# Attention of layer 1: scores and maxima in 32-row tiles, exponentials over two banks, no masked keys

## Chip, cores, metric

One Trainium2 chip, one program on 8 cores (two dies of four). The time is device microseconds of the slowest core. The cores don't talk to each other; each handles 512 query tokens of one batch element.

## What is computed

Two transformer layers with adaptive layer norm over x of shape (4, 1024, 128). Layer 0 has causal attention with 16 heads of 64 and a gated MLP of 8 experts; layer 1 has this attention and then a shared and 8 routed experts. Only layer 1's attention is touched:

```
q, k, v = h @ Wq + bq, h @ Wk + bk, h @ Wv + bv      # 128 channels = 16 heads of 8
q, k = rotary(q), rotary(k)
probs = softmax(q k^T / sqrt(8))                      # 1024 keys, no mask
ctx = probs v;   x = x + ga * ctx
```

## The kernel before

A core runs its stages one after the other, each a block of per-engine instruction streams in a hand-written order with semaphores between them: setup, attention 0, layer norm, experts 0, layer norm 3, `project1` (q, k, v of layer 1), `attention1`, layer norm 4, experts 1, store.

`attention1` (L1813) treats the 16 heads as four quads (`QUADS`) of four heads, for 512 queries (`CHUNK`) and 1024 keys (`SEQ`, eight tiles of 128). A head has 8 channels. The spread jobs (`xq`, `xk`) multiply q and k, kept as a high and a low half in f16, by selector matrices. The result has 32 rows per head: high, low and high copies of the channels, so that one product of 32 rows gives a score in nearly full precision, and one row more (`key_pad`) that takes the negated maximum of the query. All four heads of a quad stand in the 128 rows of `xq[g]` and `xk`.

To separate the heads, VectorE multiplies `xk` by a 0/1 column for each head (L2083) and writes four tiles `xk_head[g][j]` that are zero outside the head's 32 rows. Every matmul then has all 128 rows.

For a quad there are two passes. The maxima pass (jobs `("max", j, k)`, L1903) multiplies a tile of 128 queries by 1024 keys, two matmuls into a `wide` tile of two PSUM banks, and VectorE reduces the 1024 columns (L2094). When all 16 maxima are there, VectorE writes `minus_max` (L2105), and a shift job spreads the queries again and adds `minus_max` through an identity matmul (L1917) to give `xq_shift`. The score pass (L1948) multiplies 128 keys by 512 shifted queries, into a ring of three banks (`SCORE_RING`); ScalarE takes the exponential, head by head, into `probs` (L1973); and `pv` (L1927) multiplies values, padded to 32 columns a head, by the probabilities in f32, the four heads in four column tiles of the array. One column of the values holds a constant, which gives the sums.

The order comes from `slot_jobs1`. There are seven slots, g = -2 to 4, of eight steps (a step is a key tile). In slot g quad g's scores run (0 to 3), two maxima jobs per step of quad g + 1, and the spreads of quad g + 2; the masks come in step 5 and the shift job last. So the spreads of quads 0 and 1 and the maxima of quad 0 run before any score. The close (L1910, then L2055 to L2070) places contexts and sums and normalises. GpSimd copies the values of a quad (L2042), and splits the MLP weights of the next stage into halves (L2026 to L2032), three of 18 parts in a slot; SP's queue loads them into a ring of three.

## Time and profile before

| | |
|---|---|
| median of 3 runs | 1365.41 us (1364.68 to 1365.97) |
| profiled execution | 1365.65 us |
| its span, slowest core (core 3) | 1363.8 us |
| spans of the 8 cores | 1348.1 to 1363.8 us |
| TensorE, VectorE, ScalarE, GpSimd busy | 91%, 71%, 53%, 59% |
| `attention1` on core 3 | 1147.0 to 1291.3 us |

The span runs from the first to the last instruction of a core. Matmul durations overlap, so TensorE can show nearly all of a stretch busy and yet take more work; what one matmul adds is the distance between two starts.

### The profile page before, as it was taken

The page shows a single profiled execution, that of the slowest core. Times are in us where ns is not written, and L with a number is a line of the kernel's source. Part 1 is how long each engine was busy: PE and PEld are TensorE (multiplying, and loading weights), DVE is VectorE, ACT ScalarE, POOL GpSimd, SP SyncE. Part 2 cuts the span into 40 slices and gives each one's busy share as a digit, 9 for nine tenths or more (in the row PEclk, how much of TensorE's full clock was granted, in tenths as well). Part 3 has the DMA queues.
Part 4 walks back from the last instruction along what each step waited for, and adds up shares of the span by engine and source line. Part 5 has one row for each costly group of instructions (what it writes and reads, how often), then busy time and mean ns, then how long its engine had stood idle before and what let it go on. Part 6 is the DMA issues. An engine that isn't in the chain of part 4 may idle for free. (4 is left out here: it accounts for less than half of the span.)

```text
span 1363.8 us, 25410 instructions; the slowest of 8 cores (1348.1 to 1363.8 us)
## 1 busy us (share of the span) xinstructions
PE 1243.5 (91%) x9706; PEld 527.1 (39%) x9706; DVE 965.1 (71%) x2208; ACT 729.6 (53%) x1028; POOL 798.9 (59%) x573
## 2 busy tenths in 40 slices
PE   2499999999999999999999999999889985799787
PEld 2244444444444444444444444444344421122133
DVE  3757777787778787788777788767258787777145
ACT  2165555555555554555545554455267642376576
POOL 1455777667675577655667556665447643846166
PEclk9899999999999999999999999999968876799989
DMA  7000000000000000000000000000000002110000
GB/s 227 25 9 9 9 9 16 10 9 9 9 17 9 9 1 1 2 1 1 2 1 1 1 2 1 2 2 1 1 1 1 1 23 78 55 31 24 1 1 8
DMA packets 11371, 21.20 MB, mean 16 GB/s; under 512 B 1116, under 2 KB 5468, under 8 KB 10996
## 3 DMA queue, kind: packets, MB, share of 16 engines
q1 hardware_dynamic: 7092, 17.49, 4.1%
q10 hardware_dynamic: 4160, 2.10, 0.6%
q8 instruction: 78, 1.28, 0.4%
q14 instruction: 41, 0.34, 0.1%
HBM read 19.32 MB, written 0.26 MB: 14 GB/s over the span
## 5 line engine op out<-in xcount | busy, mean ns | idle before, releaser
L1218 POOL TENSOR_TENSOR total<-total,probs 128x1024 f32<-128x1024 f32 (+2 forms) x320 | 545.8, 1706 | 335.2 <-PE o L987 315.5
L1097 ACT ACTIVATE probs<-pair_banks 128x1024 f32<-128x1024 f32 (+2 forms) x320 | 240.1, 769 | 301.0 <-PE pair_banks L977 161.5
L1268 DVE CUSTOM_DVE_ANT_0 masked<-pair_banks,consts_sb 128x384 bf16<-128x384 f32 (+3 forms) x512 | 222.8, 486 | 31.9 <-PE pair_banks L1016 28.4
L987 PE MATMUL o<-probs,values 128*64 128x512 f32 (+3 forms) x1280 | 242.4, 482 | 0.4 <-ACT probs L1097 0.4
L1271 DVE TENSOR_REDUCE maxima<-pair_banks 128x2 f32<-128x1024 f32 x128 | 156.8, 1226 | 20.8 <-PE pair_banks L1016 14.2
L1597 POOL TENSOR_TENSOR hidden_low<-active,hidden_high 128x512 f16<-128x512 f32 x100 | 116.8, 1172 | 49.8 <-ACT hidden_high L1575 47.2
L1016 PE MATMUL pair_banks<-k_high,q_high 64*128 64x512 f16 (+3 forms) x768 | 128.2, 331 | 7.3 <-DVE maxima L1268 2.7
L961 PE MATMUL pair_banks<-q_high,k_high 64*128 64x512 f16 (+3 forms) x768 | 126.9, 327 | 4.0 <-ACT probs L1097 3.4
L963 PE MATMUL pair_banks<-q_high,k_low 64*128 64x512 f16 (+3 forms) x768 | 125.2, 323 | 0.0
L965 PE MATMUL pair_banks<-q_low,k_high 64*128 64x512 f16 (+3 forms) x768 | 125.2, 323 | 0.0
L977 PE MATMUL pair_banks<-shift,shift_rows 64*128 64x512 f16 (+3 forms) x768 | 125.2, 323 | 0.0
L987 PEld LDWEIGHTS o<-probs,values 128*64 128x64 f32 x1280 | 69.6, 135 | 102.9 <-issue 100.9
L1343 DVE SCALAR_TENSOR_TENSOR xT<-pair_banks,mod,xT 128x1024 f32<-128x1024 f32 x32 | 41.1, 1284 | 83.9 <-PE pair_banks L1060 83.9
L2094 DVE TENSOR_REDUCE quad_maxima<-wide 128x1 f32<-128x1024 f32 x64 | 75.8, 1219 | 24.8 <-PE wide L1903 24.8
L1583 ACT ACTIVATE active<-hidden,cols 128x512 f32<-128x512 f32 x100 | 68.8, 689 | 37.4 <-PE hidden L1509 35.2
L1016 PEld LDWEIGHTS pair_banks<-k_high,q_high 64*128 64x128 f16 x768 | 37.1, 93 | 112.3 <-issue 44.0
L1973 ACT ACTIVATE probs<-scores 128x512 f32<-128x512 f32 x128 | 69.0, 600 | 21.6 <-PE scores L1948 21.1
L1097 ACT ACTIVATE total<-pair_banks 128x1024 f32<-128x1024 f32 x64 | 62.0, 1021 | 28.6 <-PE pair_banks L977 28.6
L961 PEld LDWEIGHTS pair_banks<-q_high,k_high 64*128 64x128 f16 x768 | 37.3, 94 | 99.0 <-DVEq L1260 31.6
L1256 DVE SCALAR_TENSOR_TENSOR q_low<-pair_banks,bqk,q_high 128x1024 f16<-128x1024 f32 x32 | 41.1, 1284 | 46.9 <-ACT q_high L1109 46.9
L1060 PE MATMUL pair_banks<-normed,w_out 128*128 128x512 f32 x128 | 62.8, 614 | 3.2 <-ACT values L1129 2.6
L1292 DVE RECIPROCAL compact<-sums_turned 32x16 f32<-32x16 f32 x256 | 62.6, 245 | 4.1
(316 smaller groups left out, 2508.8 us busy)
## 6 DMA issues: line engine op xcount, KB each, us to landing
w_raw<-in_w SPq DMA_DIRECT2D x16, 256.0 KB, 2.7
mlp_raw<-in_up SPq DMA_DIRECT2D x9, 256.0 KB, 2.8
mlp_raw<-in_down SPq DMA_DIRECT2D x9, 256.0 KB, 2.7
xT<-in_xT SPq DMA_DIRECT2D x1, 2048.0 KB, 18.0
tokens<-in_L_attn_x ACTq DMA_DIRECT2D x3, 512.0 KB, 28.0
w_qkv_raw<-in_w_qkv SPq DMA_DIRECT2D x3, 512.0 KB, 15.0
rope_sb<-in_rope SPq DMA_DIRECT2D x1, 1536.0 KB, 8.4
wmod<-in_wmod SPq DMA_DIRECT2D x1, 768.0 KB, 9.8
```

The source lines that it names most:

```text
L961: pe.matmul(out[:, s, 0:n], k_high[par][rows, keys], q_high[par][rows, here], start=True, stop=False)
L963: pe.matmul(out[:, s, 0:n], k_low[par][rows, keys], q_high[par][rows, here], start=False, stop=False)
L965: pe.matmul(out[:, s, 0:n], k_high[par][rows, keys], q_low[par][rows, here], start=False, stop=False)
L977: pe.matmul(out[:, s, 0:n], chip.shift_rows[rows, :], shift[par][rows, here], start=False, stop=True).then_inc(score_ready, 1)
L987: pe.matmul(o_psum[DH0 * s:DH0 * (s + 1), c, q0 - c * CHUNK:q0 - c * CHUNK + n], v[i % 2][:, j, s, :], probs_of(i, u)[:, s, :], start=(j = ...
L1016: first, ins = (pe.matmul(out[:, s, 0:n], q_high[par][rows, k * P:(k + 1) * P], k_high[par][rows, c * CHUNK:c * CHUNK + n], start=True, st ...
L1097: nc.scalar.activation(probs_of(i, u), src[:, :, 0:unit(u)[3]], ACT.Exp, scale=SCALE).then_inc(probs_ready, 1)
L1218: nc.gpsimd.tensor_tensor(acc, acc, probs_of(i, u), ALU.add).then_inc(added, 1)
L1268: nc.vector.tensor_tensor_reduce(masked[turn.bank][:, s, 0:n], src[:, s, 0:n], const(chip, "mask_strip")[:, CHUNK - n:], 1.0, LOWEST, ALU. ...
L1271: nc.vector.tensor_reduce(maxima[:, :, c, k:k + 1].rearrange("p s k -> p (s k)"), src[:], AX_X, ALU.max).then_inc(free, 1)
L1597: nc.gpsimd.tensor_tensor(low[t % RING][:], active[t % RING][:], high[t % RING][:], ALU.subtract).then_inc(low_ready, 1)
L2094: nc.vector.tensor_reduce(maxima[:, j, k:k + 1], wide[job.bank][:], AX_X, ALU.max).then_inc(wide_free[job.bank], 1)
```

## The change

Scores and maxima no longer use masked keys. `xk[g]` is kept for each quad, and a head's 32 rows of it and of `xq` or `xq_shift` are multiplied in a 32-row tile of the array (`tile_position=(32 * j, 0)`). The `xk_head` tiles, L2083 and its semaphore are gone.

PSUM is divided anew: `scores` is two tiles of two banks, one for heads 0 and 1, one for 2 and 3; `small` is a ring of three single banks for maxima, spreads and shifts; one bank for the context. A maxima job is one matmul and one reduce over 512 keys, so there are 32 per quad in place of 16, and a fold `top` joins the two halves. An exponential covers two heads (1024 columns), two per step. `probs` has three buffers for two.

The order is one list of steps from -9 to 32. Four maxima jobs come in each step from -9 to 22, for heads 2, 3, 0, 1, between the score halves of heads 0, 1 and 2, 3, so that they lead the scores by nine steps; spreads of quad 0 come first of all, those of later quads three to one steps ahead of their maxima; the shift job of a quad comes one step before its scores. In each step before 0 TensorE also makes one matmul whose result nobody reads (`KEEP_WARM1`). VectorE, not ScalarE, copies the contexts. The close is the same but writes to `scores[0]`. GpSimd fills four value tiles at the start, and then does all 18 MLP parts in a row.

```diff
-MAX_JOBS = [("max", j, k) for j in range(4) for k in range(QUERY_TILES)]
-SHIFT_STEP, SPREAD_STEP, MASK_STEP, CLOSE_STEP = STEPS1 - 1, 2, 5, 0
...
+LEAD = 1
+PROBS1_RING = 3
+KEEP_WARM1 = 1
+SMALL_BANKS = 3
+FIRST_STEP = -(STEPS1 + LEAD)
+
+
+def spread_steps(g):
+
+    jobs = (("xq", g), ("xk", g, 0), ("xk", g, 1))
+    if g == 0:
+        return [(FIRST_STEP, x) for x in jobs]
+    return [(STEPS1 * g - STEPS1 - LEAD - 3 + n, x) for n, x in enumerate(jobs)]
+
+
+def small_jobs1():
+
+
+    for t in range(FIRST_STEP, QUADS * STEPS1 + 1):
+        jobs = [x for g in range(QUADS) for step, x in spread_steps(g) if step == t]
+        m = t - FIRST_STEP
+        if m < QUADS * STEPS1:
+            jobs += [("max", m // STEPS1, j, m % STEPS1 // OWN_CHUNKS, m % OWN_CHUNKS) for j in (2, 3, 0, 1)]
+        if t % STEPS1 == STEPS1 - LEAD and 0 <= t // STEPS1 + 1 < QUADS:
+            jobs.append(("shift", t // STEPS1 + 1))
+        for x in jobs:
+        steps[t] = jobs
     return steps, number
...
-        xk_head = [[sb(f"xk{g}_head{j}", [P, SEQ], F16) for j in range(4)] for g in range(2)]
-        xk_head += [[sb(f"xk{g}_head{j}", [P, SEQ], F16) for j in range(4)] for g in range(2, QUADS)]
-        values = [sb(f"values{v}", [P, SEQ // P, 4, 32], F32) for v in range(2)]
-        probs = [[sb(f"probs1_{v}{j}", [P, CHUNK], F32) for j in range(4)] for v in range(2)]
+        values = [sb(f"values{g}", [P, SEQ // P, 4, 32], F32) for g in range(QUADS)]
+        probs = [sb(f"probs1_{v}", [P, 4, CHUNK], F32) for v in range(PROBS1_RING)]
         context = [sb(f"context{g}", [P, CHUNK], F32) for g in range(QUADS)]
+        maxima = [sb(f"quad_maxima{v}", [P, 4, QUERY_TILES, OWN_CHUNKS], F32) for v in range(2)]
+        top = sb("quad_top", [P, 4, QUERY_TILES], F32)
-        wide = [ctx.enter_context(nc.psum_tensor(f"wide{k}", [P, SEQ], F32)) for k in range(2)]
-        scores = [ctx.enter_context(nc.psum_tensor(f"scores1_{k}", [P, CHUNK], F32)) for k in range(SCORE_RING)]
+        scores = [ctx.enter_context(nc.psum_tensor(f"scores1_{k}", [P, 2, CHUNK], F32)) for k in range(2)]
+        small = [ctx.enter_context(nc.psum_tensor(f"small1_{k}", [P, CHUNK], F32)) for k in range(SMALL_BANKS)]
...
+            def run_job(x):
+                n = number[x]
+                out = small[n % SMALL_BANKS]
+
+                pe.wait_ge(small_free[n % SMALL_BANKS], n // SMALL_BANKS)
...
                 elif x[0] == "max":
-                    _, j, k = x
+                    _, g, j, k, c = x
-                        pe.wait_ge(xk_ready, 4 * (g + 1) + j + 1)
-                    for c in range(2):
-                        ins = pe.matmul(out[:, c * CHUNK:(c + 1) * CHUNK], xq[ng][:, k * P:(k + 1) * P],
-                                        xk_head[ng][j][:, c * CHUNK:(c + 1) * CHUNK], start=True, stop=True)
+                    ins = pe.matmul(out[:], xq[g][ROWS1[j], k * P:(k + 1) * P], xk[g][ROWS1[j], c * CHUNK:(c + 1) * CHUNK],
+                                    start=True, stop=True, tile_position=(32 * j, 0))
                 else:
 
+                    pe.wait_ge(minus_ready, x[1] + 1)
...
+            def score(t, half):
+                g, u = divmod(t, STEPS1)
+                if t >= 1:
+
+                    pe.wait_ge(probs_ready, 2 * (t - 1) + half + 1)
+                if u == 0 and half == 0:
+
+                    pe.wait_ge(shift_ready, g + 1)
+                for s in range(2):
+                    j = 2 * half + s
+                    pe.matmul(scores[half][:, s, :], xk[g][ROWS1[j], u * P:(u + 1) * P], xq_shift[g % 2][ROWS1[j], :],
+                              start=True, stop=True, tile_position=(32 * j, 0)).then_inc(score_ready, 1)
+
+            def pv(t):
+                g, u = divmod(t, STEPS1)
+                if u == 0:
+
+                    pe.wait_ge(values_ready, g + 1)
+                    if g >= 1:
+
+                        pe.wait_ge(o_taken, g)
+
+                pe.wait_ge(probs_ready, 2 * (t + 1))
                 for j in range(4):
-                    pe.matmul(o_psum[32 * j:32 * j + 32, :], values[g % 2][:, u, j, :], probs[u % 2][j][:],
+                    pe.matmul(o_psum[32 * j:32 * j + 32, :], values[g][:, u, j, :], probs[t % PROBS1_RING][:, j, :],
                               start=(u == 0), stop=(u == STEPS1 - 1), tile_position=(0, 32 * j)).then_inc(pv_done, 1)
...
-                for u in range(STEPS1):
-                    for j in range(4 if attend else 0):
-                        n = UNITS1 * g + 4 * u + j
-                        if n >= SCORE_RING:
-
-                            pe.wait_ge(probs_ready, n - SCORE_RING + 1)
-                        pe.matmul(scores[n % SCORE_RING][:], xk_head[g][j][:, u * P:(u + 1) * P], xq_shift[g % 2][:], start=True, stop=True).then_inc(score_ready, 1)
-                        if j == 0:
-                            jobs(steps[u][0:1])
-                        elif j == 2:
-                            jobs(steps[u][1:-1])
-                        elif j == 1 and u > 0:
-                            pv(u - 1, g)
-                    if attend and u == STEPS1 - 1:
-                        pv(u, g)
-                    jobs(steps[u][1:][-1:] if attend else steps[u])
...
+            for t in range(FIRST_STEP, QUADS * STEPS1 + 1):
+                maxima_jobs = [x for x in steps[t] if x[0] == "max"]
+                for x in steps[t]:
+                    if x[0] in ("xq", "xk"):
+                        run_job(x)
+                if t < 0:
+                    for _ in range(KEEP_WARM1):
+                        pe.matmul(scores[1][:, 1, :], q_sel[:, 0:P], chip.q1[0][:, 0:CHUNK], start=True, stop=True)
+                if attending(t):
+                    score(t, 0)
+                for x in maxima_jobs[0:2]:
+                    run_job(x)
+                if attending(t):
+                    score(t, 1)
+                for x in maxima_jobs[2:4]:
+                    run_job(x)
+                for x in steps[t]:
+                    if x[0] == "shift":
+                        run_job(x)
+                if attending(t - 1):
+                    pv(t - 1)
+
+            pe.wait_ge(o_taken, QUADS)
+            for n, name in enumerate(("place_ctx", "place_sum")):
+                for q in range(QUADS):
+                    ins = pe.matmul(scores[0][32 * q:32 * q + 32, n, :], const(chip, name), context[q][:], start=True, stop=True,
+                                    tile_position=(0, 32 * q))
+            ins.then_inc(closed, 1)
...
+            def take(x):
+                n = number[x]
+                src, free = small[n % SMALL_BANKS], small_free[n % SMALL_BANKS]
+
+                act.wait_ge(job_ready, n + 1)
+                if x[0] == "xk":
...
+                    nc.scalar.activation(xk[g][:, c * CHUNK:(c + 1) * CHUNK], src[:], ACT.Identity, bias=const(chip, "key_pad")).then_inc(free, 1)
+                else:
+                    nc.scalar.copy((xq[x[1]] if x[0] == "xq" else xq_shift[x[1] % 2])[:], src[:]).then_inc(free, 1)
+
+                act.wait_ge(free, n // SMALL_BANKS + 1)
+                act.sem_inc(shift_ready if x[0] == "shift" else spread_ready, 1)
+
+            for t in range(FIRST_STEP, QUADS * STEPS1):
+                for x in steps[t]:
+                    if x[0] in ("xq", "xk"):
+                        take(x)
+                for half in range(2 if attending(t) else 0):
+                    if half == 0 and t >= PROBS1_RING:
+
+                        act.wait_ge(pv_done, 4 * (t - PROBS1_RING + 1))
+
+                    act.wait_ge(score_ready, 2 * (2 * t + half + 1))
+                    nc.scalar.activation(probs[t % PROBS1_RING][:, 2 * half:2 * half + 2, :], scores[half][:], ACT.Exp, scale=SCALE)\
+                        .then_inc(probs_ready, 1)
+                for x in steps[t]:
+                    if x[0] == "shift":
+                        take(x)
...
         def _(pool):
-            for v in range(2):
-                ins = nc.gpsimd.memset(values[v][:], 0.0).then_inc(pads_clear, 1)
+            for g in range(QUADS):
+                ins = nc.gpsimd.memset(values[g][:], 0.0).then_inc(pads_clear, 1)
...
+            pool.wait_ge(pads_clear, QUADS + 1)
+            for g in range(QUADS):
+                nc.gpsimd.memset(values[g][:, :, :, DH1:DH1 + 1], WS)
+                src = chip.v1[:, :, 32 * g:32 * g + 32].rearrange("p k (j d) -> p k j d", j=4)
+                nc.gpsimd.tensor_copy(values[g][:, :, :, 0:DH1], src).then_inc(values_ready, 1)
...
-                    pool.wait_ge(job_ready, Job1(first, 0).done)
-                    src = chip.v1[:, :, 32 * ng:32 * ng + 32].rearrange("p k (j d) -> p k j d", j=4)
-                    nc.gpsimd.tensor_copy(values[par][:, :, :, 0:DH1], src).then_inc(values_ready, 1)
-                for n in range((g + 2) * MLP_PARTS // (QUADS + 2), min((g + 3) * MLP_PARTS // (QUADS + 2), MLP_PARTS)):
-                    split_mlp(n)
...
-                        job = Job1(first, number[("xk",)])
-
-                        dve.wait_ge(wide_free[job.bank], job.before + 1)
-                        for j in range(4):
-                            nc.vector.tensor_scalar(xk_head[g + 2][j][:], xk[g % 2][:], const(chip, "head_rows")[:, j:j + 1], None,
-                                                    ALU.mult).then_inc(xk_ready, 1)
...
-                        nc.vector.tensor_reduce(maxima[:, j, k:k + 1], wide[job.bank][:], AX_X, ALU.max).then_inc(wide_free[job.bank], 1)
+            for t in range(FIRST_STEP, QUADS * STEPS1 + 1):
+                for x in steps[t]:
+                    if x[0] != "max":
+                        continue
+                    _, g, j, k, c = x
+                    n = number[x]
+                    bank = n % SMALL_BANKS
+
+                    dve.wait_ge(job_ready, n + 1)
+                    nc.vector.tensor_reduce(maxima[g % 2][:, j, k, c:c + 1], small[bank][:], AX_X, ALU.max).then_inc(small_free[bank], 1)
+                    if x == ("max", g, 1, QUERY_TILES - 1, OWN_CHUNKS - 1):
+                        for y in range(n - SMALL_BANKS + 1, n + 1):
+
+                            dve.wait_ge(small_free[y % SMALL_BANKS], y // SMALL_BANKS + 1)
+                        nc.vector.tensor_tensor(top[:], maxima[g % 2][:, :, :, 0], maxima[g % 2][:, :, :, 1], ALU.max).then_inc(top_ready, 1)
+
+                        dve.wait_ge(top_ready, g + 1)
+
+                        dve.wait_ge(pads_clear, QUADS + 1)
+                        out = minus_max[:].rearrange("p k (j r) -> p j k r", j=4)[:, :, :, 3 * DH1:3 * DH1 + 1]
+                        nc.vector.tensor_scalar(out, top[:].unsqueeze(3), -1.0 / SH, None, ALU.mult).then_inc(minus_ready, 1)
+                if t >= STEPS1 and t % STEPS1 == 0:
+                    g = t // STEPS1 - 1
+
+                    dve.wait_ge(pv_done, 4 * STEPS1 * (g + 1))
+                    nc.vector.tensor_copy(context[g][:], o_psum[:]).then_inc(o_taken, 1)
...
+            dve.wait_ge(closed, 1)
+            nc.vector.transpose(turned[:], scores[0][:, 1, :]).then_inc(sums_turned, 1)
...
```

## Rows read from the trace of the kernel before

**Rows 1.** The page: busy tenths and granted clock in 40 slices of the span.
```profile
PE   2499999999999999999999999999889985799787
...
PEclk9899999999999999999999999999968876799989
```

**Rows 2.** Stretches of attention 1: busy us per engine, clock, DMA share, GB/s.
```profile
1147.00:1153.40 6.40, 4.36 (x10) 1.16 (x10) 2.46 (x4) 1.70 (x2) 5.88 (x8) 0.50 0.37 123
1153.40:1177.50 24.10, 14.77 (x35) 2.34 (x34) 22.07 (x22) 1.70 (x2) 22.43 (x17) 0.64 0.19 54
...
1209.35:1237.88 28.53, 26.32 (x141) 7.77 (x141) 20.72 (x21) 20.04 (x36) 12.80 (x10) 1.00 0.10 28
...
1263.17:1285.03 21.86, 19.44 (x96) 4.89 (x96) 0.00 (x0) 17.01 (x33) 2.21 (x2) 1.00 0.00 1
```

The five figures with counts are TensorE's matmuls, its weight loads, VectorE, ScalarE and GpSimd.

**Rows 3.** Groups by line in attention 1: busy us, mean ns, idle before.
```profile
L2094 DVE TENSOR_REDUCE quad_maxima<-wide 128x1 f32<-128x1024 f32 x64 | 75.8, 1219 | 24.8 <-PE wide L1903 24.8
...
L2029 POOL TENSOR_SCALAR mlp_raw<-mlp_raw 128x512 f32<-128x512 f32 x18 | 27.1, 1507 | 1.5
...
L2083 DVE TENSOR_SCALAR xk_head<-xk,consts_sb 128x1024 f16<-128x1024 f16 x16 | 9.1, 629 | 4.5 <-ACT xk L1985 4.5
```

**Rows 4.** Timeline of the stage's start: start us, duration us, engine, line.
```profile
1147.85 1.91 PE L1888 MATMUL wide<-k,selectors_sb 128*128 128x512 f16 x4
...
1149.80 1.11 ACT L1985 ACTIVATE xk<-wide,consts_sb 128x1024 f16<-128x1024 f32 x1 [1.12 <-PE wide L1888]
...
1153.41 7.05 DVE L2094 TENSOR_REDUCE quad_maxima<-wide 128x1 f32<-128x1024 f32 x6
```

**Rows 5.** Timeline inside two slots: value matmuls, scores, maxima and reduces.
```profile
1203.73 0.38 PE L1948 MATMUL scores<-xq_shift,xk_head 128*128 128x512 f16 x1
...
1204.04 1.07 PE L1927 MATMUL quad_context<-probs,values 128*32 128x512 f32 x8
...
1205.04 0.39 PE L1948 MATMUL scores<-xq_shift,xk_head 128*128 128x512 f16 x1
...
1205.26 0.59 PE L1903 MATMUL wide<-xk_head,xq 128*128 128x512 f16 x2
...
1205.89 1.22 DVE L2094 TENSOR_REDUCE quad_maxima<-wide 128x1 f32<-128x1024 f32 x1 [0.26 <-PE wide L1903]
...
1227.71 3.48 DVE L2094 TENSOR_REDUCE quad_maxima<-wide 128x1 f32<-128x1024 f32 x3
...
1228.99 0.60 PE L1903 MATMUL wide<-xk_head,xq 128*128 128x512 f16 x2 [0.99 <-DVE quad_maxima L2094]
```

**Rows 6.** Timeline from the last maximum of quad 1 to its first score.
```profile
1207.21 0.20 DVE L2105 TENSOR_SCALAR quad_minus_max<-quad_maxima 128x16 f16<-128x16 f32 x1
...
1209.35 0.39 PE L1948 MATMUL scores<-xq_shift,xk_head 128*128 128x512 f16 x1 [0.72 <-ACTq L1990]
```

**Rows 7.** Layer 0's attention: timeline near 500 us, then groups by form.
```profile
500.20 0.38 PE L965 MATMUL pair_banks<-q_low,k_high 64*128 64x512 f16 x2
...
500.41 0.38 PE L977 MATMUL pair_banks<-shift,shift_rows 64*128 64x512 f16 x2
...
501.80 2.89 ACT L1097 ACTIVATE probs<-pair_banks 128x1024 f32<-128x1024 f32 x3
...
L1097 ACT ACTIVATE probs<-pair_banks 128x1024 f32<-128x1024 f32 x128 | 125.3, 1025 | 31.9 <-PE pair_banks L977 31.9
...
L1328 DVE TENSOR_REDUCE mean<-pair_banks 128x4 f32<-128x512 f32 x6 | 4.1, 689 | 7.3 <-PE pair_banks L1039 7.3
```

**Rows 8.** Timeline of the closing: last context copy, first transpose.
```profile
1285.03 0.59 ACT L1994 COPY context<-quad_context 128x512 f32<-128x512 f32 x1 [1.14 <-PE quad_context L1927]
...
1287.74 0.72 DVE L2055 STREAM_TRANSPOSE batch_turned<-wide 128x512 f32<-128x512 f32 x1 [26.50 <-PE wide L1910]
```

**Rows 9.** Stretches while quad 0's maxima are taken, columns as in rows 2.
```profile
1166.00:1168.00 2.00, 1.14 (x4) 0.15 (x4) 2.00 (x2) 0.00 (x0) 1.88 (x2) 1.00 0.00 0
1168.00:1170.00 2.00, 0.00 (x0) 0.00 (x0) 2.00 (x4) 0.00 (x0) 1.87 (x2) 0.72 0.39 107
```

More of the change, by code:

```diff
@@ L1815, in attention1 @@
     SCALE = 1.0 / (float(np.sqrt(DH1)) * WS * WS)
-    UNITS1 = 4 * STEPS1
-    SCORE_RING = 3
+    ROWS1 = [slice(32 * j, 32 * (j + 1)) for j in range(4)]
     with ExitStack() as ctx:
@@ L1870, in whole, with attending, spread @@
-        def whole(run, slot):
-            first = 0
-            for g in range(-2, QUADS + 1):
-                has = (0 <= g + 1 < QUADS, 0 <= g + 1 < QUADS, 0 <= g + 2 < QUADS, g == QUADS)
-                slot(g, first, has, 0 <= g < QUADS)
-                first += len(slot_jobs1(*has)[1])
+        def attending(t):
+            return 0 <= t < QUADS * STEPS1
         @block.tensor
         def _(pe):
-            def run_job(x, job, g):
-                out = wide[job.bank]
-                ng = g + {"shift": 1, "max": 1, "xq": 2, "xk": 2, "close": 0}[x[0]]
-                pe.wait_ge(wide_free[job.bank], job.before)
-                def spread(c, sel, x, last):
-                    o = out[:, c * CHUNK:(c + 1) * CHUNK]
-                    for half in range(2):
-                        ins = pe.matmul(o, sel[:, (2 * ng + half) * P:(2 * ng + half + 1) * P], x[half][:, c * CHUNK:(c + 1) * CHUNK],
-                                        start=(half == 0), stop=(half == 1 and last))
-                    return ins
+            def spread(out, sel, x, g, c, last):
+                for half in range(2):
+                    ins = pe.matmul(out[:], sel[:, (2 * g + half) * P:(2 * g + half + 1) * P], x[half][:, c * CHUNK:(c + 1) * CHUNK],
+                                    start=(half == 0), stop=(half == 1 and last))
+                return ins
+            def run_job(x):
+                n = number[x]
+                out = small[n % SMALL_BANKS]
+                pe.wait_ge(small_free[n % SMALL_BANKS], n // SMALL_BANKS)
@@ L1902, in run_job @@
[L1902 to L1915 removed]
+                        pe.wait_ge(spread_ready, spreads.index(("xk", g, c)) + 1)
@@ L1998, in _, with load @@
         @block.sync
         def _(sp):
-            for n in range(MLP_PARTS):
+            def load(n):
                 if n >= MLP_RING:
```

155 lines of the change are left out of this document (27 added, 128 removed).

## The prediction

> **What bounds the kernel now.** I read the strip of 40 slices first [rows 1]: TensorE is at nine tenths until slice 33, and only behind it do digits fall and the granted clock dip. The change touches one stage in that part, attention 1. The table of stretches cuts the stage at its own events [rows 2]: 6.4 us until VectorE's first maximum, 24.1 us in which quad 0's maxima are taken and nothing else is wanted, three slots of about 28 us (one is left out) in which scores of a quad and maxima of the next run together, 21.86 us for the last quad's scores alone, and the closing. No engine is full in a slot: in the second one TensorE shows 26.32 of 28.53 us, but its rows overlap, VectorE 20.72, ScalarE 20.04. The groups of the stage [rows 3] say what VectorE does: 64 maxima passes over 1024 columns, 75.8 us, after 24.8 us of waiting for TensorE, and 16 passes that write masked keys, 9.1 us. The order written out by hand chains the engines: a slot step takes 28.53 / 8 = 3.6 us, though its four exponentials (0.6 each) and its two reduces (1.22 each) would each take under 2.5.
>
> **The part up to the first maximum.** Now: selector matmuls, a 1.11 us copy of both key halves, masking, four cold matmuls; the first reduce starts at 1153.41, 6.4 us after the stage's start at 1147.0 [rows 4]. After: the first key half leaves TensorE at 1147.85 + 0.43 + 0.63 = 1148.9 (four cold selector matmuls take 1.91 us, so 0.43 from start to start [rows 4]); its copy is half of one that takes 1.11 us, I take 0.7; with the semaphore it is there at about 1149.7. The idle matmul ends its issue by then; the first row-tile matmul starts at 1150.1 and takes 0.6 cold. First reduce at 1150.8. Masking is gone from this path and from every later quad.
>
> **The maxima.** 128 reduces of 512 columns replace 64 of 1024. Layer 0 has a reduce over 128x512 out of the same kind of buffer: 0.689 us against 1.219 [rows 3, 7]. Six 1024-column ones in a row take 7.05 us [rows 4], 1.175 each, so 0.044 of the duration is hidden when they queue. Bounds: 0.645 if the ring of three banks always holds the next one (82.6 us for 128), 0.689 if it never quite does (88.2 us). I take the middle, 0.667: 85.4 us, or 2.67 per step of four. So splitting costs VectorE 85.4 - 75.2 = 10.2 us of work, and dropping the masks returns 9.1: its work is level. What can be won is its idle time.
>
> **Does TensorE keep up?** A loop that VectorE must wait for in a steady step is: a reduce frees the bank, matmul (0.06, as 1227.71 + 1.22 stands against 1228.99), the last maximum's matmul until the value matmuls start (0.31), those until the next matmul (1.00), a matmul's 0.38, its hand-over of 0.04, and one reduce of 0.69 [rows 5]: 2.48 us. That is below 2.67, so VectorE sets the step, with 0.2 to spare. It needs the row tiles to run together: the next step's score pair (rows 0 to 63) and its first maximum (rows 64 to 95) must start at once. Layer 0 shows two 64-row tiles doing so, a pair each 0.21 us [rows 7]. Four 32-row tiles are shown nowhere here. TensorE's order also puts maxima behind a wait for the exponentials of the step before. Three ScalarE passes of 1024 columns take 2.89 us [rows 7]; with 1.025 for one alone that is (2.89 - 1.025) / 2 = 0.93 each, 1.87 per step against 2.67, so this wait has usually ended. Between four passes of 512 and two of 1024 little changes for ScalarE's work; the merged pass only comes later, and the third buffer of probabilities covers it.
>
> **Bubbles.** Each of nine spread jobs (quads 1 to 3; three of them in the prologue) puts a bank in the ring that ScalarE must free and 0.43 us of selector matmuls (0.85 cold) in front of the maxima. From the loop above, the next maximum is ready about 0.45 us late, cold 0.8: 6 x 0.45 + 3 x 0.8 = 5.1 us. If the ring hides them, nothing. The shift jobs: now the chain from minus_max to the next score takes 2.14 us (1207.21 to 1209.35 [rows 6]), and the same is needed after. It now lies one step ahead of the quad, where VectorE has two banks of maxima to reduce meanwhile, 1.3 us, so 0.9 remains for two of them, 1.65 for the cold one of quad 0: 3.5 us. VectorE also gets a fold of the two chunks' maxima (0.2, as the 0.20 us pass behind it [rows 6]), 4 x 0.45 = 1.8 us for both, and the context copies: two fall among maxima, 0.69 each as the 512-column pass, 1.4 us.
>
> Quad 3's minus_max is then ready at 1150.8 + 85.4 + 5.1 + 3.5 + 1.8 + 1.4 = 1248.0. The shift adds 2.14 - 0.20 = 1.9: last slot's scores at 1249.9, against 1263.17 now. **Saved 13.3 us.**
>
> **The last slot.** Without maxima its steps are set by ScalarE. After the second pass of a step ends, a matmul (0.06), value matmuls (0.31 + 1.00), score (0.38), hand-over: 1.8 us, against ScalarE's own two passes, 1.87. So 0.43 + 16 x 0.93 + 0.1 = 15.5, then 1.3 for the last value matmuls: 16.7 us against 21.86 [rows 2]. **Saved 5.1 us.** The closing keeps its order; VectorE copies the context instead of ScalarE, 0.69 for 0.59, and the 2.71 us from that copy to the transpose [rows 8] grow by 0.1.
>
> **Costed at nothing.** GpSimd's splitting of the MLP weights: 18 parts of about 4.4 us, 79 us (the longest third of a part is 27.1 / 18 = 1.5 [rows 3]), now without pause behind 7 us of fills and value copies. It ends near 1233, before the stage does, and its DMAs keep to a ring of three. If it slowed VectorE, the 1.219 of the reduces would show it already, as both ran together in the prologue. Nine idle matmuls: TensorE waits for VectorE there.
>
> **Sum.** 13.3 + 5.1 - 0.1 = 18.3 us. The profiled execution took 1365.65 us (span 1363.8 and 1.85 around it), which is 0.24 over the median of 1365.41. 1365.65 - 18.3 = 1347.35; against the median 1347.1. I say 1347.
>
> **Rivals.**
> *Bubbles hidden* (12%): spread jobs vanish in the ring and reduces queue at 0.645: 5.1 + 2.8 more, 1339. For it: 0.2 us of slack in each step. Against it: a slot of today loses much more to such hand-overs than its rows' sum.
> *Row tiles one at a time* (13%): score pair and maximum start one after the other. The loop gets 2 x 0.22 longer, 2.92 for 2.67 in 23 steps, 5.8 us, and the last slot 0.3 in 8 steps, 2.4: 1355. For it: no 32-row tile in this trace. Against it: the pairs of layer 0. The Trainium skill (TensorE: Matmul & The Clock Gate, Part 3: Packing small matmuls) states 3.07 times for four row tiles; by that a group of four would take 0.28 instead of 0.22, which lies in the slack.
> *The clock stays low* (12%, the other side): at 1.2 GHz the loop becomes 0.06 + 0.53 + 2.0 + 0.6 + 0.04 + 0.69 = 3.9 us (value matmuls doubled), 1.25 more in 23 steps, 29 us, and the last slot's step about 3.05 for 1.87, 9.5: 1347 + 38.5 = 1386, slower. It decides from the point where 18.3 / 38.5, 48% of the steps, run low. For it: the row tiles fill a quarter of the array each, the idle matmul comes once in 2.7 us, and when TensorE stood still behind the masks (nothing in 1168 to 1170) the granted clock did fall, to a mean of 0.72 in these 2 us [rows 9]. Against it: with two matmuls per reduce, 1.14 us of rows in 2, the clock was still 1.00 [rows 9], and in the last slot too [rows 2]; the value matmuls alone take 1.00 of 2.67. The Trainium skill (the same page, Part 4: PE-mode transpose) says that transposes do not count as busy "the same way"; if narrow tiles were treated so, this rival would come true. No run here shows it.
> The forecast itself has 60%, its own range 1343 to 1352. The remaining 3% is for no net change.
>
> **Range and chances.** 80%: 1338 to 1359, from hidden bubbles to serial tiles plus some low clock. A measurement of this kernel can tell about 0.2%, 2.7 us. Faster 0.86, same 0.03, slower 0.11.
>
> **What would show it.** First reduce 3.8 us after the stage's first matmul; reduces of 0.69 us, 128 of them, VectorE near 2.7 us per step with little idle; score and maximum matmuls starting together; granted clock 1.00 from quad 0's scores on; last slot near 16.7 us; ScalarE passes of 1.02. I am wrong if VectorE's idle time stays (the hand-written order still chains it), or if the clock row shows 0.5 in the slots.

## Result and the profile after

The changed kernel takes 1348.18 us (median of 4 runs, 1343.82 to 1348.81) against 1365.69 us: ratio 0.9859, 95% interval 0.9829 to 0.9888. That is 17.5 us less; 1347 us had been forecast. The profiled execution took 1347.56 us, its slowest core is now core 0 with a span of 1345.8 us. In some executions of every kernel here the cores of one die show a lower clock and take longer; the ratios and times given are of the others. Cores reach attention 1 at different times (1133.7 to 1144.6 us here, 1131.1 to 1147.0 before), so the sound measure of the change is the length of the stage on each core, from GpSimd's first fill to the end of the last addition into `xT`. Over the eight cores it was 144.0 to 145.8 us, mean 144.8, and is 124.8 to 128.3, mean 127.5: 17.3 us less.

Stretches of attention 1 on core 0 after, cut at the events of [rows 2] and [rows 9] (busy us of TensorE's matmuls, its weight loads, VectorE, ScalarE, GpSimd; clock; DMA share; GB/s):

```profile
1144.57:1148.33 3.76, 3.72 (x10) 1.07 (x10) 0.00 (x1) 1.96 (x3) 3.76 (x5) 0.50 0.64 204
1148.33:1170.95 22.62, 20.78 (x47) 4.25 (x46) 19.80 (x32) 1.96 (x3) 21.38 (x23) 0.50 0.16 47
1170.95:1175.73 4.78, 2.59 (x8) 0.77 (x10) 3.70 (x6) 0.58 (x1) 4.45 (x5) 0.50 0.21 55
1175.73:1191.00 15.27, 13.32 (x62) 2.10 (x64) 9.94 (x16) 8.93 (x9) 14.43 (x11) 0.50 0.20 55
...
1199.88:1223.97 24.09, 20.11 (x144) 4.57 (x141) 20.86 (x36) 18.06 (x21) 22.67 (x18) 1.00 0.19 54
1223.97:1249.50 25.53, 20.32 (x157) 4.96 (x153) 21.61 (x38) 18.86 (x21) 5.02 (x4) 1.00 0.00 1
1249.50:1266.51 17.01, 14.46 (x104) 2.83 (x104) 0.69 (x1) 15.08 (x16) 0.00 (x0) 1.00 0.00 1
```

The first reduce comes after 3.76 us, where it was 6.4 [rows 2]; a slot takes 24 to 25.5 us for 28.5; the last slot 17.0 for 21.86. But look at the clock column: TensorE has 1.2 GHz (0.50) from the stage's start to 1191, 15 us behind quad 0's first score. In the kernel before the clock was low for most of this part too (on core 3 high only from 15 to 22 us behind the stage's start), but it was up for good 3 to 6 us behind that score.

The groups that answer to [rows 3] and [rows 7] (busy us, mean ns, idle before and its releaser):

```profile
L2039 DVE TENSOR_REDUCE quad_maxima<-small 128x1 f32<-128x512 f32 x128 | 79.4, 683 | 19.7 <-PE small L1894 19.2
...
L1986 ACT ACTIVATE probs<-scores 128x1024 f32<-128x1024 f32 x64 | 61.5, 1022 | 14.7 <-PE scores L1914 13.5 <-ACT xk L1969 0.7 <-ACT xq L1971 0.4
```

Of VectorE's idle 19.7 us, as of the 24.8 before, nearly all is waiting for TensorE. Where it falls is seen in the timeline. A step of quad 0 at the low clock (start us, duration us):

```profile
1182.25 0.61 PE L1914 MATMUL scores<-xq_shift,xk 32*128 32x512 f16 x2
...
1182.96 2.48 DVE L2039 TENSOR_REDUCE quad_maxima<-small 128x1 f32<-128x512 f32 x4 [1.38 <-PE small L1894]
...
1183.70 0.60 PE L1894 MATMUL small<-xk,xq 32*128 32x512 f16 x1 [0.41 <-DVE quad_maxima L2039]
...
1184.23 1.94 PE L1928 MATMUL quad_context<-probs,values 128*32 128x512 f32 x8
...
1186.10 0.61 PE L1914 MATMUL scores<-xq_shift,xk 32*128 32x512 f16 x2
```

and steps of quad 2 at the high one:

```profile
1231.58 15.22 DVE L2039 TENSOR_REDUCE quad_maxima<-small 128x1 f32<-128x512 f32 x24
...
1234.87 0.38 PE L1894 MATMUL small<-xk,xq 32*128 32x512 f16 x1 [0.37 <-DVE quad_maxima L2039]
...
1235.18 1.06 PE L1928 MATMUL quad_context<-probs,values 128*32 128x512 f32 x8
...
1236.18 0.39 PE L1914 MATMUL scores<-xq_shift,xk 32*128 32x512 f16 x2
...
1236.18 0.39 PE L1894 MATMUL small<-xk,xq 32*128 32x512 f16 x2
...
1237.73 1.06 PE L1928 MATMUL quad_context<-probs,values 128*32 128x512 f32 x8
```

High: 2.55 us from value matmuls to value matmuls. The score pair and two maxima start together, and TensorE waits 0.37 us for VectorE in each step. The timeline draws 24 reduces as one piece, but it joins what lies less than 0.15 us apart. The stretch (columns as above) shows the waits:

```profile
1231.58:1246.80 15.22, 12.60 (x93) 2.64 (x93) 14.89 (x25) 11.21 (x12) 0.00 (x0) 1.00 0.00 0
```

VectorE is busy 14.89 of 15.22 us: it waits 0.07 us at each of the five turns from one step to the next. So both engines wait, and what sets the step is a loop through both. The first reduce of a step (0.69) frees the bank of the fourth maximum; 0.06 later that matmul starts, 0.31 later the value matmuls, 1.00 later the next scores and maxima, and 0.49 later the first reduce of the next step: 2.55. VectorE alone would need 2.40, as four reduces in a row take 2.48, so that they start 0.60 apart.

Low: 3.85 us, value matmuls of 1.94 instead of 1.06, and VectorE waits 1.38.

One more thing stands in the timeline of core 0, ahead of quad 0's shift job. The pass that writes `minus_max` takes 1.17 us, where the same pass of quads 1, 2 and 3 takes 0.20:

```profile
1171.12 1.15 POOL L2026 TENSOR_TENSOR up<-mlp_raw,up 128x512 f16<-128x512 f32 x1
1171.16 1.17 DVE L2050 TENSOR_SCALAR quad_minus_max<-quad_top 128x16 f16<-128x16 f32 x1
```

It begins just after a pass of GpSimd has begun and ends 0.06 us after it. On all eight cores every `minus_max` pass of more than 0.25 us ends 0.05 or 0.06 us behind a GpSimd pass. Others ran beside one in 0.20; what decides this was not measured. Cores 4 and 6, whose first `minus_max` took 0.20, have their first score at 30.2 us behind the stage's start and a stage of 126.9; the five with 1.17 to 1.19 have 31.2 and 128.3.

### The profile page after: what moved, and what is told of

Same layout as the page of the kernel before. It is cut to its first block and busy times, and to the rows that moved or that the text cites. A ratio compares the mean times of both kernels' runs of the same rounds, so it can differ in the third digit from the quotient of the medians.

```text
span 1345.8 us, 25384 instructions; the slowest of 8 cores (1334.7 to 1345.8 us)
## 1 busy us (share of the span) xinstructions
PE 1213.6 (90%) x9715; PEld 511.5 (38%) x9715; DVE 968.7 (72%) x2264; ACT 721.4 (54%) x964; POOL 799.5 (59%) x577
## 5 line engine op out<-in xcount | busy, mean ns | idle before, releaser
L961 PE MATMUL pair_banks<-q_high,k_high 64*128 64x512 f16 (+3 forms) x768 | 126.9, 327 | 4.0 <-ACT probs L1097 3.4
L2039 DVE TENSOR_REDUCE quad_maxima<-small 128x1 f32<-128x512 f32 x128 | 79.4, 683 | 19.7 <-PE small L1894 19.2
L1986 ACT ACTIVATE probs<-scores 128x1024 f32<-128x1024 f32 x64 | 61.5, 1022 | 14.7 <-PE scores L1914 13.5
```

The lines of the kernel that those rows point to most:

```text
L961: pe.matmul(out[:, s, 0:n], k_high[par][rows, keys], q_high[par][rows, here], start=True, stop=False)
L2039: nc.vector.tensor_reduce(maxima[g % 2][:, j, k, c:c + 1], small[bank][:], AX_X, ALU.max).then_inc(small_free[bank], 1)
```

## Experiments

Twelve runs; all ratios are to the kernel before, with 95% intervals. "Stage" is the mean length of attention 1 over the eight cores of the profiled execution, worked out from the starts of the same instructions in each core's trace. It says more than the time, as the cores reach the stage up to 16 us apart. All distances in us below are from the stage's start.

**Idle matmuls left out.**

```diff
-KEEP_WARM1 = 1
+KEEP_WARM1 = 0
```


> The nine idle matmuls of the prologue are left out, nothing else. In the changed kernel every core ran at 1.2 GHz through the whole prologue and until 8 to 15 us behind quad 0's first scores, with the idle matmuls in it. Theory A (one idle matmul per step does nothing for the clock): the stage keeps its 127.5 us (mean of the eight cores) within 1 us, and the clock rises at the same place, with quad 1's or quad 2's spread matmuls. Theory B (they carry part of the activity that brings the rise in quad 0): the rise comes later by a step or more of 3.86 us, and the stage grows by 1.3 us for each such step.

Ratio 0.984 (0.9757 to 0.9923), stage 126.2, seven cores 125.0 to 126.0 and one 130.6, whose clock was low again from 53 to 77 us. The first score stands at 28.3 us. In the changed kernel it is at 30.2 on the two cores whose first `minus_max` pass took 0.20 us, and at 31.2 on the five where that pass took 1.17 or more; here it took 0.26 to 0.51. So at the low clock the nine idle matmuls cost 1.9 us, and 1.0 of the 2.9 on core 0 is the longer pass. They brought no rise: behind the first score the clock rose after 7 to 16 us without them and 7 to 17 with them. Theory A held for the clock, but not for the time: it had allowed 1 us and the stage is 1.3 shorter.

**Four idle matmuls per step of the prologue.** Behind every maxima job:

```diff
                 for x in maxima_jobs[0:2]:
                     run_job(x)
+                    idle(1)
```


> One idle matmul over all 128 rows behind each maxima job of the prologue, 36 in place of 9. Theory A (what holds the clock down is that TensorE's real work there is in 32-row tiles, or too little): the clock rises to 2.4 GHz in the prologue, as it did in the kernel before; quad 0's steps then take 2.55 us from the start where they took 3.86, which gives 4 x 1.3 = 5 us, and cold bubbles behind the spread jobs and the shift (0.9 three times, 1.76) shrink by half, 2 us more: stage 120 to 121 us instead of 127.5. Theory B (the clock falls again when the scores start, as narrow tiles do not hold it): rise in the prologue, but quad 0 slow again, stage 125 to 127. Against both: the idle matmuls delay maxima and cost more than they give, stage above 128.

Ratio 0.9961 (0.9926 to 0.9997), and the cores part. Four had 2.4 GHz from 3 us on and kept it for 30: stage 124.6. The others stayed low until 53 to 68 us: first score at 46.1 us, stage 139.7 to 144.5. The windows of core 3 (high) and of core 2 (low):

```profile
1142.00:1169.10 27.10, 26.32 (x89) 7.63 (x87) 23.68 (x38) 4.06 (x7) 25.69 (x28) 0.98 0.24 66
1169.10:1173.30 4.20, 2.25 (x17) 0.74 (x17) 3.55 (x6) 3.92 (x4) 3.95 (x4) 1.00 0.24 68
1173.30:1183.00 9.70, 8.87 (x43) 1.26 (x42) 6.39 (x11) 5.01 (x6) 9.12 (x8) 0.53 0.24 61
```
```profile
1142.00:1186.00 44.00, 43.37 (x86) 8.43 (x84) 25.68 (x38) 3.87 (x6) 41.59 (x39) 0.50 0.22 61
```

In this run the idle matmuls went with a high clock where it was high at 3 us, and did not raise the low one, where they only made work at half speed. On the four high cores the clock fell at 33.4 us, when the scores had begun, for 10 us: theory B there. On the other four neither theory's rise came, and the outcome is the one that was set against both.

**All 128 rows, no masks.**

```diff
-    SCALE = 1.0 / (float(np.sqrt(DH1)) * WS * WS)
-    ROWS1 = [slice(32 * j, 32 * (j + 1)) for j in range(4)]
+    SCALE = 0.001 / (float(np.sqrt(DH1)) * WS * WS)
+    ROWS1 = [slice(0, P) for j in range(4)]
...
-                                    start=True, stop=True, tile_position=(32 * j, 0))
+                                    start=True, stop=True)
```


> Scores and maxima of each head multiply all 128 rows (so they hold the sum over the four heads of the quad, and the exponentials use a scale smaller by 1000 to keep the sums above zero; the separation of heads is left out), with everything else as in the changed kernel. That takes the row tiles away without bringing masks back. Theory A (row tiles matter by running together): the TensorE loop of a step gets two matmuls longer, 2.48 + 0.43 = 2.9 us against 2.55, in 18 warm steps 6.5 us, and the last slot's step grows from 1.91 to about 2.2, 2.4 us. Theory B (narrow tiles also keep the clock low): the clock rises early, in the prologue, and gives back 5 to 7 us, so the stage comes out about level, 126 to 130 us. If only A held, 136 us.

Ratio 0.9863 (0.981 to 0.9915), stage 128.0, as theory B had it. The clock is up on all cores after 3 to 6 us and, but for 3 to 7 us around the first score, stays. The steps (core 3) are longer, 2.92 us and more:

```profile
1190.72 1.07 PE L1928 MATMUL quad_context<-probs,values 128*32 128x512 f32 x8
...
1193.64 1.07 PE L1928 MATMUL quad_context<-probs,values 128*32 128x512 f32 x8
```

**One row tile for all heads.**

```diff
-    ROWS1 = [slice(32 * j, 32 * (j + 1)) for j in range(4)]
+    ROWS1 = [slice(0, 32) for j in range(4)]
...
-                                    start=True, stop=True, tile_position=(32 * j, 0))
+                                    start=True, stop=True, tile_position=(0, 0))
```


> All four heads use rows 0 to 31 of the array, tile (0, 0) (so all four compute head 0 of the quad; the other heads are left out). Matmuls stay 32 rows high but cannot run together. If concurrency of the tiles is worth what the prediction's second rival said, a warm step takes about 2.9 us instead of 2.55 and the last slot's step about 2.2 instead of 1.91: stage 9 us longer, 136. If the rows used set the clock, it behaves as in the changed kernel (low until quad 0's scores are half through), which tells this run from full_rows. Rival: tiles never ran together in a way that mattered, stage 127.5 within 1 us.

All four heads then compute head 0. Ratio 1.0143 (1.0057 to 1.0228), slower than before; stage 139 to 167, mean 153. At the high clock the step is 2.92 us, what the rival of the serial tiles had priced (core 3):

```profile
1244.09 1.07 PE L1928 MATMUL quad_context<-probs,values 128*32 128x512 f32 x8
...
1247.01 1.07 PE L1928 MATMUL quad_context<-probs,values 128*32 128x512 f32 x8
```

But the clock was low until 51 to 57 us on three cores and until 77 to 112 on five. I had expected 136: concurrency was right, the clock was missed by far. This run and full_rows have the same order and the same count of matmuls, and neither runs tiles together: at the high clock 2.92 us is the step of both. They differ in the rows, and in the data and the scale of the exponentials that come with them.

**Row tiles alone, in the old order.** Masks out, tiles in, all else as before:

```diff
-                        pe.matmul(scores[n % SCORE_RING][:], xk_head[g][j][:, u * P:(u + 1) * P], xq_shift[g % 2][:], start=True, stop=True).then_inc(score_ready, 1)
+                        pe.matmul(scores[n % SCORE_RING][:], xk[g][ROWS1[j], u * P:(u + 1) * P], xq_shift[g % 2][ROWS1[j], :], start=True, stop=True,
+                                  tile_position=(32 * j, 0)).then_inc(score_ready, 1)
```


> The kernel before with one part of the change alone: masked keys gone, each head's 32 rows of the spread keys multiplied in its own row tile; order of work, banks, the four exponentials of 512 columns and the 1024-column maxima stay. Theory (what the change won was mostly the order and the finer ring, because the old step was chained by hand-overs rather than by TensorE's rows): the stage goes from 144.8 to about 136: 3 us at the start for the first masks, 3.6 in quad 0's maxima, 1 to 2 in each slot. Rival (the row tiles are the gain): near the changed kernel, 128 to 130. Further rival (narrow tiles keep the clock low and nothing else in this order brings it back): slots at 1.2 GHz, stage above 145.

1376.7 and 1378.4 us, with 1359.9 to 1364.9 for the kernel before: about 1.1% slower. Stage 140 to 163, mean 156.5: the last rival, low clock in the slots. In the last slot a core has either 2.60 us a step, what it has before, or (core 1) this:

```profile
1266.00:1290.00 24.00, 19.60 (x82) 2.54 (x74) 0.00 (x0) 13.09 (x26) 0.00 (x0) 0.50 0.00 1
```
```profile
1280.47 1.94 PE L1926 MATMUL quad_context<-probs,values 128*32 128x512 f32 x8
...
1284.22 1.94 PE L1926 MATMUL quad_context<-probs,values 128*32 128x512 f32 x8
```

3.75 us a step at 1.2 GHz. So the part of the change that looks like its heart makes the kernel slower when done alone.

**Old order, all 128 rows, no masks.** The same edit with `ROWS1` of 128 rows and the smaller scale.

> The kernel before without masked keys and without row tiles: every score and maximum multiplies all 128 rows (so it holds the sum over the quad's four heads, with the exponentials' scale smaller by 1000; the separation of heads is left out). Its partner in the new order and banks took 128.0 us of stage, the kernel before 144.8. This run splits those 16.8 us into the masks and the order. Theory (the order with its finer ring is the larger part): the masks' removal gives 1.5 us before the first maximum, 3.5 in quad 0's maxima and about 1 in each of three slots, so 136 us, and the order the other 8. Rival (masks were the smaller matter, the order nearly all): 141 or more. Rival (masks nearly all): 131 or less. The clock should go as in the kernel before, high from about 2 us behind quad 0's first score, as TensorE's rows are the same.

Ratio 0.993 (0.9861 to 1.0), stage 138.0 (136.4 to 138.9). Of the three, the theory with its 136 is nearest; it had 8 us for the order. This gives a split: masks 144.8 - 138.0 = 6.8 us, order 138.0 - 128.0 = 10.0 us. "Order" is all that is left of the change beside the row tiles: the list of steps, the banks, the merged exponentials, GpSimd's order. The clock did not go as in the kernel before, which the expectation had said: it was up from 13 us on five cores and from 16 to 19 on three, and fell for 3 to 7 us only, near the first score, so some of either figure is the clock's. The 138.0 also stand beside the 156.5 of the row tiles in the same order: there the 32-row tiles cost 18.5 us of stage.

VectorE shows what either part is. From the stage's start to the last maximum, on one core each of the kernel before, this run, full_rows and the changed kernel:

```profile
1147.00:1260.94 113.94, 97.39 (x457) 27.19 (x458) 84.91 (x83) 62.58 (x110) 74.81 (x60) 0.87 0.15 42
```
```profile
1137.92:1244.07 106.15, 93.43 (x457) 26.88 (x458) 76.44 (x67) 62.67 (x110) 73.99 (x60) 0.94 0.16 45
```
```profile
1142.32:1242.47 100.15, 92.69 (x449) 27.76 (x450) 82.08 (x136) 55.54 (x62) 80.15 (x67) 0.97 0.17 48
```
```profile
1144.57:1246.80 102.23, 87.09 (x451) 18.66 (x451) 82.57 (x136) 55.35 (x62) 80.08 (x67) 0.77 0.16 47
```

Without masks VectorE is busy 76.44 us for 84.91 and idle 29.7 for 29.0: the masks' part is VectorE's work. In the new order it is busy 82.08 and idle 18.1: the order's part is VectorE's idle time, 11.6 us, of which the smaller passes take 5.6 back.

**Exponentials head by head.**

```diff
-                    nc.scalar.activation(probs[t % PROBS1_RING][:, 2 * half:2 * half + 2, :], scores[half][:], ACT.Exp, scale=SCALE)\
-                        .then_inc(probs_ready, 1)
+                    for s in range(2):
+                        act.wait_ge(score_ready, 2 * (2 * t + half) + s + 1)
+                        nc.scalar.activation(probs[t % PROBS1_RING][:, 2 * half + s, :], scores[half][:, s, :], ACT.Exp, scale=SCALE)\
+                            .then_inc(probs_ready, 1)
```


> The changed kernel with the exponentials taken head by head again, four passes of 512 columns per step in place of two of 1024, same banks and same order. ScalarE's step is 4 x 0.50 = 2.0 us against 1.9: under the 2.55 that VectorE sets in the slots, so nothing there; the last slot, which ScalarE sets, gets about 8 x 0.1 = 1 us longer. Stage 128 to 129 on cores whose clock rises where it did. If the merged exponentials were what shortened the steps, 131 or more.

Ratio 0.9873 (0.9856 to 0.989), stage 125.9, which is below 127.5 only because the clock rose early, at 37 us, on six cores. On core 3, with the late rise, it is 128.9 against 128.3, and from the last maximum to the last score 17.8 against 17.4. Merging is worth about half a microsecond.

**Idle matmuls where TensorE waits anyway.** None in the prologue; eight behind quad 0's shift job, four behind step 0's maxima, written to `o_psum`, which is not yet in use:

```diff
+                idle({-1: 8, 0: 4}.get(t, 0))
                 if attending(t - 1):
                     pv(t - 1)
```


> No idle matmuls in the prologue, but eight over all 128 rows behind the shift job of quad 0 and four more behind the maxima of step 0, where TensorE otherwise waits for the copy and for the table load of the exponential. Theory (in quad 0 the clock is low because the 32-row tiles and the value matmuls alone do not bring it up; a dense stretch over all rows does): first score 2 us later than in the run without idle matmuls (30.3 behind the stage's start), but 2.4 GHz from there on, so that five steps of 3.86 us become 2.55: stage 126.2 - 6.5 + 2 = 121.7. Rival (the clock falls again as soon as narrow tiles prevail): stage 126 to 128.

Ratio 0.9872 (0.9851 to 0.9893), stage 123.8: first score at 29.9 to 30.4 with the clock high on all eight cores. Four kept it, 122.1 to 122.4; four lost it 53 us into the stage for 10 us, 125.3 or 125.4. Theory (121.7) and rival (126 to 128) again each came near on half of the cores.

**A burst in the first step.** `idle(9)` between the two pairs of step -9's maxima, one behind each later maximum of the prologue, four and six around the first score.

> Nine idle matmuls over all rows in the middle of the first prologue step, then one behind each maxima job, four behind quad 0's shift and six behind step 0's maxima. The burst costs VectorE about 2.3 us once. Theory: the clock rises within the first 8 us on every core and stays up to the end of the stage; cores that had it so in the run with 36 idle matmuls took 124.6 with a fall of 9 us in quad 0; without the fall (3 x 1.3) and with the burst's cost: 123 us on all cores, none with the 139 to 144 us of the cores that stayed low there. Rival: the burst does not bring the rise on some cores, and these take 140 us or more.

Ratio 0.9899 (0.9867 to 0.9931), stage 128.9. Five cores 124.6 to 124.9; on three the clock, high from 2.7 us, went low at 9.5 and stayed low until 43.7, with the idle matmuls in the way, 135.8. One of these, core 0:

```profile
1150.00:1181.00 31.00, 31.00 (x64) 6.31 (x64) 18.56 (x29) 1.96 (x3) 29.20 (x22) 0.50 0.22 59
```

The rival was right that some cores would lose, wrong about the reason and the price (140 or more): the rise came, the clock fell again. So one idle matmul per maximum does not always hold a high clock either.

**The fill, and one idle matmul in each step.**

```diff
+                    if j == 0 and n > number[("shift", 0)]:
+                        pe.matmul(out[:], q_sel[:, 0:P], chip.q1[0][:, 0:CHUNK], start=True, stop=True)
                     ins = pe.matmul(out[:], xq[g][ROWS1[j], k * P:(k + 1) * P], xk[g][ROWS1[j], c * CHUNK:(c + 1) * CHUNK],
```


> The run with eight and four idle matmuls around quad 0's first score, and in every later step with maxima one more idle matmul over all 128 rows, written to the bank of the third maximum before its own matmul. In that run half of the cores lost the clock again about 53 us into the stage for 10 us and took 125.4 us, the others kept it and took 122.3. Theory (the steady step of row tiles leaves TensorE's activity near where the clock falls, and its 0.37 us wait for VectorE in each step has room for one more matmul): all cores keep 2.4 GHz from the first score on, stage 122 to 123 on all eight, the time about 1 us under the run without it and 3 us or more under the changed kernel. Rival (the extra matmul with its change of tile shape lengthens TensorE's loop beyond VectorE's 2.54 us): step 2.7 to 2.9, stage 126 to 130 on all cores.

1337.1 us (1336.83 to 1337.84), ratio 0.9828 (0.9809 to 0.9847); stage 122.35, with all eight cores in 122.1 to 122.5. The clock is high on all from the first score to the closing. The theory held. This version is faster than the kernel before, and its stage is shorter than the changed kernel's on every core. The added matmul costs the step nothing: 2.55 us, and 3.09 with a spread job, as in the changed kernel at the high clock. Of such a step with a spread job, on core 3:

```profile
1181.95 0.39 PE L1896 MATMUL small<-xk,xq 32*128 32x512 f16 x2
...
1182.69 0.39 PE L1895 MATMUL small<-q,selectors_sb 128*128 128x512 f16 x1
...
1183.01 0.56 PE L1896 MATMUL small<-xk,xq 32*128 32x512 f16 x2
...
1183.50 1.06 PE L1930 MATMUL quad_context<-probs,values 128*32 128x512 f32 x8
```

**Both once more on one chip.**

> The changed kernel once more, unaltered, beside the next run on one chip. If its low clock in the prologue and in quad 0 is its own and not a chance of one execution, its stage again takes 126 to 128.5 us on most cores, with the rise 42 to 47 us behind the stage's start on them and perhaps one or two cores earlier. If that was chance, several cores take 123 or less.

> The version with eight and four idle matmuls around quad 0's first score and one in each later step with maxima, once more, on the chip of the changed kernel's repeat. Stage 122 to 123 us on all eight cores again, and the time 4 to 6 us under the changed kernel's on the same chip.

The changed kernel: ratio 0.9893 (0.9855 to 0.993), stage 127.8; four cores 128.3 with the rise at 42 to 47 us, three 124.9 with the rise at 37, one 134.5 with the rise at 53. Not chance of one execution, but a spread of its own, wider than expected. The version with fill and hold: ratio 0.9835 (0.979 to 0.9881), stage 122.1 to 122.4 on six cores, as expected, and 123.9 on two, where the clock rose 1 us behind the first score. The intervals of the two ratios overlap, so the times alone do not settle it; the medians, 1350.6 and 1343.2, lie 7.4 us apart and the mean stages 5.1.

## Why the prediction was right, and where not

The time is off by 1.2 us, the stage's gain by 1.0 (18.3 forecast, 17.3 mean). That is closer than its steps deserve: some were wrong one way and some the other, and that they cancelled is luck. Of core 0, in the prediction's terms:

- *First reduce after 3.8 us*: 3.76.
- *Reduces 85.4 us, 2.67 per step*: mis-sized. 32 steps of 2.55 are 81.6 us, 3.8 less than forecast. The lower bound of 0.645 for a queued reduce came from six in 7.05 us [rows 4], some of which had waited; the three in 3.48 [rows 5] give (3.48 - 1.22) / 2 = 1.13, so 0.09 of a pass is hidden, and here it is 0.683 - 0.60 = 0.08.
- *VectorE sets the step, TensorE's loop with 0.2 to spare*: wrong about which. The loop measures 2.55 for 2.48 (its hand-over takes 0.10 for 0.04) and VectorE needs only 2.40, so the loop sets the step. The forecast came near because 2.55 lies between the two.
- *Row tiles run together*: right. one_tile gives 2.92 where they can't, as the rival said.
- *Granted clock 1.00 from quad 0's scores on*: wrong, the step that failed outright. The low clock was a rival with 12%, priced at 3.9 us a step; it came true for four steps, 3.85 each. Not in the forecast are VectorE's waits there, about 4.3 us. The argument against this rival took the clock of 1.00 from a stretch of 2 us [rows 9] inside the one high piece of that core's prologue; over the whole of quad 0's maxima [rows 2] has 0.64.
- *Spread bubbles 5.1 us*: VectorE waits 0.90 three times in the prologue (0.8 forecast) and 0.60 or 0.61 at the high clock (0.45): about 6.5. *Shift 3.5*: 1.76 and twice 1.11, 4.0.
- *Minus_max of quad 3 ready 101.0 us into the stage*: 102.8. The reduces' 3.8 us too much had paid for most of the clock.
- *Last slot 16.7*: 17.01; the step is ScalarE's two passes, 1.9. *Closing*: 2.74 from copy to transpose, for 2.81.
- *Idle matmuls at nothing*: wrong, 1.9 us by idle0. An idle matmul also stands in front of a spread job's matmuls and the next maximum: VectorE's wait behind each spread job of the prologue is 0.90 us with them and 0.47 without.
- *GpSimd at nothing*: wrong, by up to 1.4 us on this core. The reduces kept their 0.683, as forecast, but beside GpSimd's passes the first `minus_max` took 1.17 for 0.20 and two folds 0.41 and 0.35 for 0.18. The argument from the reduces' 1.219 could not show this: on the slowest core before, GpSimd was idle while three of the four `minus_max` passes ran, and now it works almost without pause until 1229.24.

The forecast said that VectorE's work would stay level and its idle time be won. Up to the last maximum (core 3 before, core 0 after) 9.4 of the 11.7 us won are idle time and 2.3 are work, so that was right in the main. The experiments add which part of the change did it: the order the idle time, at the price of more passes, and the masks the work.

What the row tiles add to these 16.8 us is next to nothing in the changed kernel, 127.5 against full_rows' 128.0, which is less than its own cores differ. Core 0 of both shows why. The tiles save 2.7 us between the first score and the last maximum (71.1 for 73.8) and 1.8 from there to the last score (17.1 for 18.9), and the first score comes 4.8 later (31.2 for 26.4), at the low clock. With fill and hold these are 66.0, 17.1 and 30.4. Its prologue has no idle matmuls, so the 5.6 us between 128.0 and 122.35 are not the tiles' alone.

On the clock the evidence is: same order, same count of matmuls; with 128 rows it rises within 6 us on every core, with 32 rows in four tiles at 42 to 47 us on seven of eight, with 32 rows in one tile at 51 to 112 us. That one_tile is worse, though its matmuls run one after the other, speaks against the shorter time of tiles run together as the reason. TensorE shows 31 us busy of 31 in the burst run's core 0 and has 1.2 GHz. The Trainium skill (TensorE: Matmul & The Clock Gate, Part 1: The HAM clock gate) says that sustained activity of the array releases the clock; a busy TensorE in the profile is not enough for that here, and the measurement decides. The Trainium skill (the same page, Part 3: Packing small matmuls) states 3.07 times for four row tiles; the step of 2.55 against 2.92 agrees with tiles that run together, and no run here times four tiles alone. Why the clock stays low with narrow tiles was not measured, nor what decides on which cores it rises early; both stay open.

## To carry to other kernels

When a change makes TensorE's work smaller or narrower, forecast its clock as a step of its own, stretch by stretch, and put idle matmuls only where the engine truly waits: with 36 of them in the prologue the first score came at 46.1 us on the cores with the low clock and at 28.6 on the others. Here the row tiles had a high clock on all cores, and kept it, only with idle matmuls at TensorE's own waits and one more in each step. When two engines both show waits in a steady step, look for the loop through both. Where a short pass lies on the path, ask what GpSimd does at that moment. Do each part of a change alone before crediting it: here the row tiles alone made the kernel slower.

## Not expected of the hardware

- 32-row tiles keep the clock low that 128-row matmuls in the same places raise: 153.3, 127.5 and 128.0 us of stage for one tile, four tiles, and all rows.
- One execution has cores in both clocks doing the same work: 124.6 and 144 us in the run with 36 idle matmuls.
- A 512-column reduce costs 0.60 us in a queue though its record lasts 0.683, and a 1024-column one 1.13 though its record lasts 1.219: 0.08 or 0.09 hidden in both.
- A VectorE pass over 16 columns took 1.17 us in place of 0.20, ending 0.06 us after a GpSimd pass that had begun just before it, while 512-column reduces out of PSUM kept their 0.683 beside the same GpSimd passes.
